# Two layers of gated cross attention: first key rows sent alone, constants made earlier, pieces placed anew

**Profile.** How to read it: one execution, slowest core, us unless ns; L and a number is a source line. 1 busy time by engine, 2 the same in 40 slices (tenths; PEclk the granted TensorE clock), 3 DMA queues, 4 the chain that set the end, 5 groups by cost and what they waited for, 6 DMA issues and landing times.

```text
span 3349.8 us, 112266 instructions
## 1 busy us (share of the span) xinstructions
PE 3105.2 (93%) x46028; PEld 1693.7 (51%) x46028; DVE 2753.4 (82%) x4879; ACT 2511.7 (75%) x5152; POOL 487.3 (15%) x981
## 2 busy tenths in 40 slices
PE   5878999999999999999999999999999999999887
PEld 2444554555545555554555545455554555555444
DVE  5667888888888888888888888888888888888784
ACT  2766877778787887778778787877877777787765
POOL 2111111111011111111111111111111111111100
PEclk6989999999999999999999999999999999999999
DMA  5413424323243431424333243431424333242210
GB/s 150 137 43 91 123 85 125 91 83 84 83 124 91 116 97 52 117 78 120 91 97 87 71 119 91 116 101 51 116 83 114 92 98 77 79 119 85 84 28 6
DMA packets 145009, 309.52 MB, mean 92 GB/s; under 512 B 39620, under 2 KB 94584, under 8 KB 144504
## 3 DMA queue, kind: packets, MB, share of 16 engines
q1 hardware_dynamic: 143352, 301.99, 32.3%
q10 hardware_dynamic: 1152, 0.33, 0.0%
HBM read 160.08 MB, written 142.15 MB: 90 GB/s over the span
## 4 chain that ended last, share of the span: by engine, by line
PE 64%; ACT 11%; DVE 9%; DMA 8%; issue 6%; SPq 1%; POOL 1%; DVEq 0%; POOLq 0%; ACTq 0%
PE PV L1464 19%; PE ST L1443 15%; PE MX L1411 12%; PE MX L1392 7%; ACT probs L1002 7%; PE ST L1392 7%; DVE mx L1145 5%; DMA key_rows<-kpart 4%; DMA KX<-key_rows 2%; DMA QX<-max_rows 1%; PE MX L1423 1%; PE MX L1417 1%; POOL probs L860 1%; ACT kpart L970 1%; DVE wide_b L1271 1%
## 5 line engine op out<-in xcount | busy, mean ns | idle before, releaser
L1002 ACT ACTIVATE probs<-ST 128x512 f32<-128x512 f32 (+2 forms) x3584 | 1917.4, 587 | 631.4 <-PE ST L1443 625.0
L1145 DVE TENSOR_REDUCE mx<-MX 128x2 f32<-128x804 f32 x2048 | 1953.5, 990 | 283.5 <-PE MX L1411 271.6
L1464 PE MATMUL PV<-probs,VX 128*9 128x256 f32 x13312 | 1045.3, 386 | 1.1 <-ACT probs L1002 0.6
L1411 PE MATMUL MX<-KX,QX 62*128 62x402 f32 x4096 | 846.3, 403 | 63.1 <-DVE mx L1145 27.2
L1443 PE MATMUL ST<-QX,KX 64*128 64x256 f32 (+1 forms) x6656 | 797.7, 315 | 103.2 <-ACT probs L1002 72.3
L1443 PEld LDWEIGHTS ST<-QX,KX 64*128 64x128 f32 (+1 forms) x6656 | 541.3, 184 | 517.0 <-ACT probs L1002 447.9
L1411 PEld LDWEIGHTS MX<-KX,QX 62*128 62x128 f32 x4096 | 404.6, 187 | 382.2 <-DVE mx L1145 156.9
L1464 PEld LDWEIGHTS PV<-probs,VX 128*9 128x9 f32 x13312 | 197.9, 88 | 314.6 <-issue 221.6
L848 POOL CAST npart<-nm 128x8 fp32r<-128x8 f32 x192 | 37.9, 197 | 1143.1 <-DVE nm L1160 906.9
L860 POOL TENSOR_SCALAR_AFFINE_SELECT probs<-probs 128x512 f32<-128x512 f32 x128 | 81.7, 639 | 643.6 <-ACT probs L1002 643.6
L829 POOL TENSOR_TENSOR kpart<-kpart 128x512 f32<-128x512 f32 (+1 forms) x128 | 133.3, 1041 | 281.1 <-ACT kpart L971 281.1
(11 more groups left out here) (188 smaller groups left out, 2479.5 us busy)
## 6 DMA issues: line engine op xcount, KB each, us to landing
key_rows<-kpart SPq DMA_DIRECT2D x64, 1601.0 KB, 8.5
KX<-key_rows SPq DMA_DIRECT2D x256, 400.2 KB, 5.4
query_rows<-qpart SPq DMA_DIRECT2D x128, 256.0 KB, 2.3
QX<-query_rows SPq DMA_DIRECT2D x64, 256.0 KB, 4.4
ctx<-in_ctx SPq DMA_DIRECT2D x32, 384.0 KB
max_rows<-nT SPq DMA_DIRECT2D x768, 2.0 KB, 1.4
QS<-query_rows SPq DMA_DIRECT2D x32, 256.0 KB, 6.3
KS<-query_rows SPq DMA_DIRECT2D x32, 256.0 KB, 7.5
```

The source lines that it names most:

```text
L1002: a.activation(probs[0:rows, slot % P_RING, half * cols:(half + 1) * cols], act_bank(t, unit)[0:rows, 0:cols], ACT.Exp).then_inc(act_free, 1)
L1145: v.reduce_max(mx[:, k, first:first + QT * 4 + 1:QT * 4], banks[:, :, 0:MXW[n % 4]], AX_X).then_inc(dve_free, 1)
L1411: last = t_.matmul(banks[:, j * CHUNK:j * CHUNK + keys], max_operand(side, h, slice(q * P, (q + 1) * P)), max_operand(KX, h, slice(at, at ...
L1464: last = t_.matmul(PV[32 * j:32 * j + D + 1, lo:T], vals[0:n, tile, h, :], probs[0:n, k % P_RING, at * (T - lo):(at + 1) * (T - lo)], star ...
```

**Timings so far.**

| what | value |
|---|---|
| median of 3 runs | 3352.94 us (3342.97 to 3355.54) |
| profiled execution | 3351.54 us, span 3349.8 us |
| granted TensorE clock, mean | 0.978 |
| TensorE busy | 3105.2 us, 93% |
| VectorE busy | 2753.4 us, 82% |
| ScalarE busy | 2511.7 us, 75% |
| GpSimd busy | 487.3 us, 15% |
| TensorE's scores waiting for the exponentials (L1443 for L1002) | 75.6 us in 260 waits |
| first score matmul starts at | 74.90 us |

**Computes.**

```python
def reference(x, ctx_512, g_xattn, g_ffn, ...):      # x 16x256x128, ctx_512 16x1601x64, all f32
    x = x + tanh(g_xattn[0]) * L0_xattn(layernorm(x), ctx_512)
    x = x + tanh(g_ffn[0])   * L0_ffn(layernorm(x))
    x = x + tanh(g_xattn[1]) * L1_xattn(layernorm(x), ctx_512, ctx_512)
    x = x + tanh(g_ffn[1])   * L1_ffn(layernorm(x))
    return x
# L0_xattn: 16 heads of 8; causal softmax attention over 256 tokens
#           plus softmax cross attention over 1601 context rows, then @ Wp + bp
# L0_ffn:   rmsnorm, 8-bit rounding, ternary weights: 128 -> 512, relu squared, 512 -> 128
# L1_xattn: softmax cross attention over the 1601 context rows, 16 heads of 8, @ Wo + bo
# L1_ffn:   router softmax, best 2 of 8 experts, silu(gate) * up, down (128 -> 256 -> 128)
```

**Change tried.** The copies of key rows of turn -1 go out in two sends: first the 32 partitions of quad 0 (`keys0`, with a semaphore of its own), later the other 96 (`other_keys`); the reload of quad 0 follows at slot 15 and the queries are ordered around it. The loads of all but the first weights wait for the context. GpSimd makes identity, masks and ones at its start instead of in the piece `s_pool`, which keeps the other fills. The places of pieces and transfers in all turns are changed: in the tables, by per-slot loads for the spread of the maximum steps (`MORE_LOAD`), by shifts for single turns (`SHIFTED`), and for two of the pieces that turn maxima (`TURN_AFTER`). One wait is added ahead of expert 0's gate.

```diff
--- before.py
+++ after.py
@@ -96,18 +96,18 @@
 
 
 BESIDE = [{
-    0: ["ctxT1.0", "ln2a", "Y1.3"], 1: ["ln2b"], 2: ["yT1"], 3: ["ctxT1.1"], 4: ["proj1"], 5: ["ln3a"], 6: ["xb1"],
-    8: ["xT1", "ln3b"], 10: ["xT2"], 12: ["qc1"], 13: ["val1.0", "router"], 14: ["route1"], 15: ["key1.0", "Y0.0"],
-    16: ["Y0.1", "val1.2"], 19: ["route2", "val1.1"], 20: ["route3", "key1.1"], 21: ["val1.3"], 22: ["key1.2"],
-    24: ["key1.3"], 28: ["gate0"], 29: ["up0"], 30: ["gate1"], 31: ["prT", "down0", "Y0.2"], 33: ["up1", "gate2"],
+    1: ["ln2a", "Y1.3"], 2: ["ln2b"], 3: ["yT1", "ctxT1.0"], 4: ["proj1", "ctxT1.1"], 6: ["xb1"], 7: ["ln3a"],
+    8: ["ln3b"], 10: ["xT2", "xT1"], 12: ["qc1"], 13: ["val1.0", "router"], 14: ["route1"], 15: ["key1.0", "Y0.0"],
+    16: ["Y0.1", "val1.2"], 18: ["route2", "val1.1"], 20: ["route3", "key1.1"], 21: ["val1.3"], 22: ["key1.2"],
+    24: ["key1.3"], 28: ["gate0"], 29: ["up0"], 30: ["gate1"], 31: ["prT", "down0"], 33: ["up1", "gate2", "Y0.2"],
     34: ["down1"], 35: ["Y0.3"], 39: ["up2"], 41: ["gate3"], 42: ["down2", "up3"], 43: ["gate4", "down3"],
-    44: ["Y0.4"], 45: ["up4"], 47: ["down4", "Y0.5"], 49: ["gate5"], 50: ["up5"], 51: ["gate6"], 52: ["down5"],
-    54: ["up6"], 56: ["gate7", "down6"], 57: ["up7"], 58: ["down7"], 59: ["downb", "Y0.6"]}, {
-    0: ["ctxT0.0", "ln0a", "Y0.7"], 2: ["ln0b"], 3: ["yT0", "ctxT0.1"], 4: ["xb0"], 5: ["proj0", "key0.0"],
+    44: ["Y0.4"], 45: ["up4"], 47: ["down4"], 48: ["Y0.5"], 50: ["gate5"], 51: ["up5"], 52: ["gate6", "down5"],
+    55: ["up6"], 56: ["gate7", "down6"], 57: ["up7"], 58: ["down7", "downb"], 59: ["Y0.6"]}, {
+    0: ["ctxT0.0", "ln0a", "Y0.7"], 1: ["ln0b"], 2: ["yT0", "ctxT0.1"], 3: ["key0.0", "xb0"], 5: ["proj0"],
     7: ["ln1a"], 8: ["key0.1"], 10: ["xT0", "ln1b", "rms0"], 11: ["qc0"], 12: ["q0"], 13: ["quant0", "key0.2"],
-    14: ["Y1.0", "k0"], 15: ["quant1"], 16: ["a1T"], 19: ["hid.0", "key0.3", "val0.0", "v0"], 21: ["hid.1"],
-    22: ["sq"], 23: ["val0.1"], 25: ["val0.3", "ssq", "val0.2"], 26: ["rms1"], 27: ["Y1.1"], 28: ["quant2"],
-    29: ["quant3", "quant4"], 31: ["quant5"], 33: ["quant6"], 35: ["a2T.0"], 38: ["a2T.1"], 42: ["ffn"], 47: ["Y1.2"]}]
+    14: ["Y1.0", "k0"], 15: ["quant1"], 16: ["a1T"], 19: ["hid.0", "key0.3", "val0.0", "v0", "hid.1"], 22: ["sq"],
+    23: ["val0.1"], 24: ["ssq"], 25: ["val0.2"], 26: ["rms1", "quant2", "quant3"], 27: ["Y1.1", "val0.3"],
+    28: ["quant4"], 30: ["quant5"], 33: ["quant6"], 34: ["a2T.0"], 36: ["a2T.1"], 42: ["ffn"], 49: ["Y1.2"]}]
 for _layer in range(2):
     for _job in JOBS[_layer]:
         _slot, _phase = _job.tile0 - TURN_AT, _layer
@@ -115,6 +115,11 @@
             _phase = 1 - _layer
             _slot += SLOTS[_phase]
         BESIDE[_phase].setdefault(_slot, []).insert(0, f"nT{_layer}.{_job.number}")
+
+
+MORE_LOAD = {
+    (0, 4): -1.0, (0, 18): 0.5, (0, 21): -0.5, (0, 25): 0.5, (0, 28): -0.5, (0, 41): -0.5, (0, 55): 0.5, (0, 56): 0.5,
+    (1, 7): -0.5, (1, 21): 0.5, (1, 32): 0.5, (1, 47): 0.5, (1, 50): 0.5, (1, 51): -1.0}
 
 
 def vector_load(phase, slot):
@@ -139,7 +144,7 @@
         deadline = SLOTS[0] * job.layer + job.tile0 - LEAD
         places = [((slot % turn) >= SLOTS[0], slot % turn - SLOTS[0] * ((slot % turn) >= SLOTS[0]))
                   for slot in range(before + 1, deadline + 1)]
-        loads = [vector_load(*place) for place in places]
+        loads = [vector_load(*place) + MORE_LOAD.get(place, 0.0) for place in places]
         level = 0.0
         while sum(max(0.0, level - load) for load in loads) < len(order):
             level += 0.01
@@ -159,11 +164,13 @@
 
 
 SEND_AT = [{
-    0: ["keys0.3"], 7: ["ctx0", "x"], 11: ["q3"], 13: ["Q3"], 26: ["keys1"], 28: ["keys1.0"], 30: ["keys1.1"],
-    44: ["keys1.2"], 59: ["keys1.3", "out"]}, {
-    5: ["ctx1"], 9: ["q0"], 11: ["q1"], 15: ["q2"], 19: ["keys0"], 20: ["Q0"], 21: ["keys0.0"], 24: ["Q1"],
+    1: ["keys0.3"], 7: ["ctx0", "x"], 11: ["q3"], 13: ["Q3"], 27: ["keys1"], 29: ["keys1.0"], 34: ["keys1.1"],
+    45: ["keys1.2"], 59: ["out", "keys1.3"]}, {
+    3: ["ctx1"], 9: ["q0"], 11: ["q1"], 15: ["q2"], 19: ["keys0"], 20: ["Q0"], 21: ["keys0.0"], 24: ["Q1"],
     25: ["Q2"], 28: ["keys0.1"], 40: ["keys0.2"]}]
 MAX_IN_AFTER = 2
+TURN_AFTER = {
+    "nT0.0": 1, "nT0.2": 1}
 
 
 SHORT_FFN = {"Y0.7": 1, "yT0": 2, "proj0": 3, "ln1a": 4, "ln1b": 6, "rms0": 6, "quant0": 8, "quant1": 9, "a1T": 11,
@@ -173,6 +180,20 @@
               "route3", "down0", "gate2", "up2", "prT", "down1", "gate3", "up3", "down2", "gate4", "up4", "down3", "gate5",
               "up5", "down4", "gate6", "up6", "down5", "gate7", "up7", "down6", "downb", "down7"]
 LAYER1 = {"ln2a": 27, "ln2b": 29, "xT1": 31, "qc1": 32, "q3": 33, "Q3": 35}
+
+
+SHIFTED = {
+    (NB, 0): {"downb": 3, "out": 1, "down7": 3, "ln3a": -1, "xb1": -1, "ln3b": -1, "router": 1, "route2": -1,
+             "key1.2": 2, "val1.1": 2, "val1.2": 2, "q3": -2, "val1.3": 1, "keys1": 3, "down2": -1, "xT2": -1,
+             "down0": -1, "key1.1": 3, "qc1": -1, "val1.0": -1, "keys1.0": 2},
+    (1, 0): {"q3": -5, "Q3": -5, "qc1": -3, "xT1": -3, "ln2b": -2, "ln2a": -2},
+    (0, 1): {"a2T.0": -1, "keys0.0": 1, "v0": -4, "yT0": -1, "proj0": -2, "ln1b": 1, "rms0": 1, "hid.0": 1,
+             "hid.1": 1, "quant1": 1, "key0.0": 1, "key0.2": -2, "keys0": 1, "val0.0": 1, "q1": -1, "q2": -1,
+             "key0.1": -1, "key0.3": 1, "xT0": 1, "qc0": 1, "q0": 1, "k0": 1, "q0.": 1, "Y0.7": -2, "ln1a": -2,
+             "xb0": -2, "Q1": -2, "Q2": -2, "ln0b": 1, "quant5": 1, "a2T.1": -1, "ffn": -1},
+    (NB - 1, 1): {"a2T.0": 1, "quant6": 2, "ln1a": -1, "hid.0": 1, "a1T": 1, "quant2": -1},
+    (NB - -1, 0): {"route2": 1, "up1": 1, "route3": 1, "down0": 1, "gate2": -1, "up2": 1, "prT": 3, "down1": -1,
+             "down2": 1, "gate4": -1, "up4": 1, "down3": 1, "up5": 1, "gate3": -3}}
 
 
 def moved_places():
@@ -205,6 +226,10 @@
     move((16, 0), (16, 1), experts)
     move((LAST, 0), (LAST, 0), {name: n for n, name in enumerate(LAST_ORDER)})
     move((LAST, 0), (LAST, 0), {"keys1.3": 0, "out": len(LAST_ORDER)})
+    for turn, shifts in SHIFTED.items():
+        for name, by in shifts.items():
+            to = moved[turn][name]
+            moved[turn][name] = (*to[:2], max(0, to[2] + by))
     return moved
 
 
@@ -213,7 +238,8 @@
 LOADS_LATER = {"s_gate": 33, "s_up": 35, "s_downw": 38, "s_downb": 41}
 FIRST_ORDER = {"ctxT0.0": 0, "ln0a": 1, "ctxT0.1": 2, "ln0b": 4, "key0.0": 6, "key0.1": 7, "key0.2": 8, "key0.3": 9, "xT0": 11, "qc0": 12,
                "q0": 13, "k0": 14, "v0": 15, "val0.0": 17, "val0.1": 18, "val0.2": 19, "val0.3": 20, "xb0": 28}
-FIRST_SENDS = {"keys0": 10, "q0": 14, "q1": 15, "q2": 16, "Q0": 17, "Q1": 18, "Q2": 19, "keys0.0": 21}
+FIRST_SENDS = {"keys0": 10, "q0": 14, "keys0.0": 15, "Q0": 16, "q1": 18, "q2": 19, "Q1": 20, "Q2": 21}
+OTHER_KEYS = {"other_keys": 17}
 MERGED = ((0, 1), (16, 0))
 MAXIMA_FROM = {(0, 1): {0: (0, 0, 36), 1: (1, 0, 2), 2: (1, 0, 3)}, (16, 0): {0: (15, 1, 37), 1: (15, 1, 46)}}
 OUT_NAMES = ("Y1.3", "yT1", "proj1", "ln3a", "ln3b", "xT2", "router", "route1", "route2", "route3", "prT", "downb", "out")
@@ -343,7 +369,7 @@
                             continue
                         if name[0:2] == "nT":
                             layer = int(name[2])
-                            n = last_step[t.i + t.at(phase, layer), layer, int(name[4])] + 2
+                            n = last_step[t.i + t.at(phase, layer), layer, int(name[4])] + TURN_AFTER.get(name, 2)
                             n = max(n, index.get((t.i, phase, slot), 0))
                         else:
                             key = "q0." if sends and name == "q0" and (t.i, phase) in ((0, 1), (FIRST, 1)) else name
@@ -351,6 +377,8 @@
                         (at[places[n]].sends if sends else at[places[n]].names).append((t, phase, name))
     for name, slot in SETUP.items():
         at[FIRST, 1, slot].names.append((turns[0], 1, name))
+    for name, slot in OTHER_KEYS.items():
+        at[FIRST, 1, slot].sends.append((turns[0], 1, name))
     for name, slot in SETUP_LATER.items():
         at[0, 0, slot].names.append((turns[0], 1, name))
     for name, slot in LOADS_LATER.items():
@@ -561,7 +589,7 @@
         key_rows = nc.dram_tensor("key_rows", [2, P, PRODUCTS, NK], F32, kind="Internal").ap()
         query_rows = nc.dram_tensor("query_rows", [4, P, PRODUCTS, T], F32, kind="Internal").ap()
         max_rows = nc.dram_tensor("max_rows", [2, PARTS * HQ, T], F32, kind="Internal").ap()
-        key_out, max_out = sem("key_out"), [sem(f"max_out{i}") for i in range(2)]
+        first_key_out, key_out, max_out = sem("first_key_out"), sem("key_out"), [sem(f"max_out{i}") for i in range(2)]
         q_out = [sem(f"q_out{i}") for i in range(4)]
 
         counted += [key_out, *max_out, *q_out]
@@ -624,7 +652,7 @@
         }
         LOADED_FIRST, LOADED = 16 * (len(context_loads) + len(query_loads)), 16 * len(loads)
         LOADED_EXPERTS = 16 * len(expert_loads)
```

(56 more changed lines are left out.)

**Forecast.** The prediction took a chain of transfers to bound the start and TensorE to fill the middle: 3353 less 13 us at the start and 8 us in the middle gives 3332 us, range 3310 to 3347.

**Effect.** Change in run time: -0.85%.

| | before | after |
|---|---|---|
| median | 3352.8 us (3342.97 to 3355.54, 5 runs) | 3321.36 us (3318.07 to 3324.96, 5 runs) |
| profiled execution: time, span | 3351.54, 3349.8 us | 3318.07, 3316.2 us |
| TensorE busy | 3105.2 us | 3103.4 us |
| granted TensorE clock, mean | 0.978 | 0.976 |
| first product with the values starts at | 77.4 us | 67.6 us |

The ratio of the runs is 0.9915 (95% interval 0.9902 to 0.9927); the quotient of the two medians, 0.9906, lies within it. TensorE does the same work; 31.8 of the 33.6 us that the span lost are time in which it stood idle.

A forecast was written before the change was run, and what follows sets the result against it.

The forecast's parts named there:

- The start: two chains, keys and weight preparation, meet near 35 us; 13 us won: Before the first maximum: quad 0's keys there near 35 us, TensorE's weight preparation done near 34; 13 us won, 10 to 15.
- Holding the other weights behind the context: 1 or 2 us either way: At the start: later loads of the other weights may add 1 or 2 us, or cost that if they come late.
- In the middle new places can only win from 116 us of idle time: 8 us: Middle, TensorE busy 2,483.74 of 2,600 us: new places win 8 us, between 25 won and 12 lost.
- the 25 us that it allowed for the middle: Middle: the most that new places were forecast to win, against 8 us expected and 12 lost at worst.
- The slower side, VectorE's pieces colliding with the maxima in 16 turns,: All 16 turns: collisions at 2.5 us a turn lose 40 us, 3380 after the start's gain; slower given chance 0.05.

The follow-up runs named there:

- new start alone: Kernel before plus quad 0's key rows sent first, its reload straight behind, GpSimd's constants early, weight loads behind the context; places as before: 3339.47 us, ratio 0.9960.
- new start and shifts on the old tables: Kernel before plus the new start and the shifts for single turns, tables for all turns as before: 3315.52 us, ratio 0.9906.

**Why the prediction came out as it did.**

The kernel went from 3352.8 to 3321.36 us, ratio 0.9915, where 3332 us were predicted with a range of 3310 to 3347: direction and range held, and one term of the sum was put in the wrong place and too small. Main cause: TensorE stands still less at both ends of the pipeline of turns. The earlier start gives some 10 us (the first product with the values starts at 67.6 instead of 77.4 us; with the new start alone the kernel took 3339.47 us, ratio 0.9960), and the shifts of pieces in single turns give the rest (with new start and shifts on the old tables it took 3315.52 us, ratio 0.9906; with the whole change but the shifts 3338.18 us, ratio 0.9960).

*The start: two chains, keys and weight preparation, meet near 35 us; 13 us won.* The mechanism held, the size was somewhat high. The first maximum moved from 48.49 to 37.57 us, 10.9 us, and the first product with the values by 9.8. That the new start alone took 13.2 us less by the medians fits 13 in part by luck: in its trace the start is 8.8 us shorter, and 4.5 us lie in the steady turns, which it leaves alone. Both chains are real: with all key rows sent at once the first maximum started at 41.73, with GpSimd's constants left late at 41.47. Two details were off. Quad 0's keys were forecast as the last to arrive; the queries' reload behind them, issued at 30.49, was what TensorE waited for last. And the weight preparation started at 28.05 as forecast, but ended at 35.7 instead of 34, mostly since one VectorE operation in it took 1.99 us instead of 0.43 while GpSimd filled QX.

*Holding the other weights behind the context: 1 or 2 us either way.* It did nothing that the traces show, and no run tests it alone: the first transposes start at 10.92 us in both, as the first of those loads is issued only 0.35 us later than before.

*In the middle new places can only win from 116 us of idle time: 8 us.* This is the step that failed. In the middle (398 to 3115 us before, 373 to 3092 after) TensorE's idle time did not move (120.9 to 120.3 us), and the stretch is no shorter (2717 and 2719 us). What the new places won (with them alone and the old start the kernel took 3331.61 us, 21 less) was won outside that stretch: the first two turns behind the start were 321 us long before and 305 after, the end behind the middle 234 and 224. The sum had no term for them, although the windows from 77 to 398 us and from 3115 us on show 44 and 40 us of idle time in 556 us, against 121 in 2717. That the measured time lies in the range is in part luck: the 25 us that it allowed for the middle cover what these ends gave.

In the second of the two turns (183 to 398 us before) a third of the 29.9 us of idle time stood in two waits, which the kernel before shows so:

```profile
189.29 0.62 PE L1417 MATMUL MX<-causal_half,ident_half 64*128 64x128 bf16 x8 [3.85 <-issue]
...
270.23 0.81 SPq L720 DMA_DIRECT2D QX<-query_rows  x2
...
274.89 0.70 PE L1411 MATMUL MX<-KX,QX 62*128 62x402 f32 x2 [6.46 <-issue]
```

The 6.46 us stand in front of layer 1's first maximum, whose queries were issued for reload only 4.7 us before; the 3.85 us in front of the first maxima over the tokens' own keys. After the change they are 1.55 and 2.25 us, and the idle time of this turn 19.8.

*The tables for all turns.* Why they brought nothing shows in TensorE's waits in the middle (line, waited for, us in total, times, longest), before and then after:

```profile
PE ST L1443 <- ACT probs L1002: 51.6, 193, 0.7
PE MX L1392 <- ACT yt L991: 10.1, 25, 0.5
...
PE MX L1411 <- DMA KX<-key_rows: 7.8, 9, 1.4
PE MX L1411 <- DVE mx L1145: 7.4, 39, 0.2
...
PE MX L1392 <- issue: 1.3, 1, 1.3
PE MX L1417 <- issue: 1.0, 1, 1.0
```

```profile
PE ST L1488 <- ACT probs L1045: 44.3, 149, 0.4
PE MX L1456 <- DMA KX<-key_rows: 16.2, 11, 2.3
PE MX L1437 <- issue: 6.3, 3, 3.0
...
PE MX L1437 <- DVE mx L1190: 3.0, 13, 0.2
...
PE MX L1456 <- DVE mx L1190: 2.6, 14, 0.2
...
PE MX L1462 <- issue: 2.1, 1, 2.1
```

Many short waits on the exponentials, on the copied sums and on VectorE's maxima are gone, 19 us in these rows; fewer but longer ones came in their place, 8.4 us more on reloaded keys and 8.4 us in four stops without a releaser ("issue"), where 2.3 us in two had been. The rest went into smaller waits that are not shown. The sum stays, and the granted clock went from 0.99 to 0.98. With the new start and shifts on the old tables the first two rows are as before (51.0 and 10.5 us), so it is the tables that changed them. With the new start and shifts, the old tables took 0.9906 of the time before and the new ones 0.9915: no difference that these runs resolve.

*The slower side, VectorE's pieces colliding with the maxima in 16 turns,* did not come: TensorE's waits for the maxima in the middle fell from 7.4 to 5.6 us.

What stays open: which of the 79 shifts matter. With eight that bring layer 1's and the tokens' own queries forward taken out, the wait in front of layer 1's first maximum came back (1.55 to 5.79 us), but the ratio did not change (0.9915). The end's 10 us were not taken apart by runs; in its trace one wait on a late reload of QX fell from 5.3 to 2.0 us, and those for VectorE's routing weights and probabilities from 5.6 to 1.2.

**What to carry to other kernels.**

In a software pipeline read idle time by stretch, the filling and emptying turns for themselves: a schedule that is good for the steady turns is reused in turns with other neighbours, and here single waits of 4 to 7 us on a late reload were won there, while hundreds of short ones in the steady turns only changed their form. Where a first result waits for a large transfer, send what it needs alone and reload it straight behind, and look at once for the next chain that ends near the same time. The new tables traded many short waits for few long ones; count both, and the clock, before calling it a gain.

**What the runs showed of the hardware.**

A break of 2.95 us on TensorE cost more than itself. From the middle of the kernel after, the timeline across it, without the other engines:

```profile
1239.48 0.50 PE L1488 MATMUL ST<-QX,KX 64*128 64x256 f32 x4
...
1240.59 0.86 PE L1437 MATMUL MX<-down,wide_b 128*32 128x128 f32 x22
1244.40 1.06 PE L1437 MATMUL MX<-down,wide_b 128*32 128x128 f32 x10 [2.95 <-issue]
1245.39 0.80 PE L1488 MATMUL ST<-QX,KX 64*128 64x256 f32 x4
```

Ten matmuls behind the break take 1.06 us where 22 ahead of it took 0.86, and the same four score matmuls 0.80 instead of 0.50: the granted clock was 1.00 from 1236 to 1241.4 us and 0.50 from 1244.4 to 1250, its 2.4 and its 1.2 GHz level. The break itself has no releaser and lies within one run of 32 like matmuls; four reloads of keys were issued at 1234.43, seven microseconds ahead of it.

The records of the DMA queues name a likely cause. Queue q8 moves instructions, 16 KB a packet, and of these one moves within the break:

```profile
q8 instruction: 1, 0.02, 2.8%
```

It takes from 1241.74 to 1243.05 us, just behind 5 us in which the key reloads kept the DMA engines fully busy, and TensorE goes on 1.36 us after its end. So it is with every stop of over 1 us that has no releaser, between 420 and 3000 us, in all nine kernels: there are 30, and each time a packet of q8 ends 1.19 to 1.69 us before TensorE goes on. The three kernels with the old tables have 1, 1 and 0 of them, the six with the new ones 3 to 6. That TensorE waits there for its own instructions, and that the new places of the reloads delay these, is inferred from the times; no run was made to test it.

The VectorE operation that took 1.99 us instead of 0.43 ran against a GpSimd fill (start, us, engine):

```profile
29.51 2.05 POOL L847 MEMSET QX<- 128x2048 f32 x1
29.86 1.99 DVE L1135 TENSOR_SCALAR a<-wide_a 128x512 bf16<-128x512 f32 x1
...
33.19 0.43 DVE L1135 TENSOR_SCALAR a<-wide_a 128x512 bf16<-128x512 f32 x1
```

It ended 0.29 us behind the fill. The Trainium skill, page "SBUF — State Buffer", section "SBUF: two separate sides", says that GpSimd and a VectorE operation in a mode that uses two ports contend for a shared pair of ports, which the one that starts first locks for its whole instruction while the other stands; this pair of instructions agrees with it. The other runs agree too, though none was made to test it: in the five others with early constants the VectorE operation of the weight preparation that met this fill took 1.62 to 2.10 us and ended 0.28 or 0.29 us behind it (in one of them its record begins 0.02 us ahead of the fill's); in the three kernels where the fill is over before, these operations took 0.43 to 0.49 us.
